# A hybrid layer with sixteen heads and routed experts: queries and keys laid out by six transfers per batch, and the side work of the heads, the scatters and the routing tables on other half steps

## The chip, the core and the metric

One Trainium2 chip, one of its cores. The metric is the device time of one execution in microseconds, the median of several runs. The engines are TensorE (PE, with its weight loads PEld), VectorE (DVE), ScalarE (ACT), GpSimd (POOL) and SyncE (SP), which only issues transfers here.

## What is computed

`x` has 8 batches of 512 rows of 128 numbers, float32. Four residual stages follow each other, with one set of expert weights for both feed-forwards:

```python
x = x + attn_a(layernorm(x))   # chunks of 32 rows: own chunk, and every chunk of the batch
x = x + ffn(layernorm(x))      # 8 experts, the best 2 of each row
x = x + attn_b(layernorm(x))   # 16 heads of 8 over 512 rows, softmax
x = x + ffn(layernorm(x))
```

In `attn_a` the local softmax is over the row's own chunk, and the cross term sums a softmax over each of the 16 chunks; then a projection. `attn_b` is ordinary attention with a head size of 8. `ffn` scales and projects each row to 8 logits, takes the two largest, and adds `weight * (gelu(x @ gate0) * (x @ gate1)) @ down` of those two experts (hidden size 256).

## The kernel before

All five engines run programs written out by hand; only semaphores order them. `res` holds `x` in SBUF throughout.

**Chunk attention** goes batch by batch, with the routing of each batch two batches behind. **The feed-forwards** are sorted by expert: POOL scatters each normalised row to two places of a DRAM array `xs` (`scatter`, 8 indirect transfers per batch), a table made on DVE (`block_table`) says which block of 128 rows belongs to which expert, and SP loads the rows of four blocks, a quad, two quads ahead (`rows_in`). A quad is two **steps** of TensorE: `ff_columns` transposes, `ff_gates` multiplies by the gate weights (three products of high and low parts), ACT makes Gelu, DVE the product (`ff_product`), then `ff_acts` and `ff_down`. DVE copies a quad's rows to `yrow`, SP stores them (`rows_out`), POOL gathers two rows per token of a batch (`gathered`, 8 indirect transfers), and DVE adds them weighted into `res` (`combine`, which can be done in quarters). The first feed-forward has 20 quads in two groups of batches, so 40 steps and two to drain; the second 22 quads in three groups: batches 0 to 3, 4 to 6, and 7. A group's gathers need all its rows stored. `beside(s)` puts other work behind step s: the rest of the chunk stage and its routing ahead, later the first steps of the heads (`ahead_beside`), and in the second the rest of the heads and its routing (`heads_beside`).

**The heads** run 8 batches of 16 steps, with two half steps each; `(s, half)` names one. In each half step TensorE makes two score products (128x512, `score`, six steps ahead, only for the row maxima) and two of keys by queries (`keys`). DVE takes the maxima of the scores (`maxima`), which go into the queries as an extra row, so that ACT's `exponentials` need no shift of their own. In the first half TensorE also adds up the values of the step before (`values`). Three PSUM banks hold scores, three hold key products, one the sums, and bank 7 is for **side work**, one piece at a time: `side_free` waits until the last piece in it was read. Side work closes the batch before (`finish_at`: to rows, normalise, project, add, normalise again, route) and prepares the next (`prepare_at`: normalise, transpose, queries, keys, values), each piece at a half step that is the same number in the program of every engine. Every fourth step `to_rows` transposes a finished group of four heads, and `max_rows` puts maxima into queries.

A batch's queries and keys are split into high and low parts (ACT copies `qh`, `kh`; POOL's `split` makes `ql`, `kl`), and laid out in DRAM in 32 rows per head, each part three times (`heads_out` on SP, per group g of four heads: three transfers of queries, three of keys, 64 KB each). POOL loads a group of queries (256 KB) and of keys (1 MB) back as soon as the same group of the running batch was used:

```python
pool.wait_ge(m[f"placed_{g}"], 16 * COPIES * (b + 1))
pool.dma_start(kp[:, :, g, :], key_rows(g)).then_inc(m[f"k_in_{g}"], 16)
```

TensorE waits for group 0 of the next batch at (10,0), in `group_placed`. POOL's program for a batch is `heads_batch`: the last keys, normalisation of the next batch, its bias, a scatter of 8, `split`, normalisation of the finished batch, then queries and keys and, up to batch 3, a gather of the first feed-forward.

## Time and profile before

| | us |
|---|---|
| median of 3 runs (lowest, highest) | 1036.5 (1034.43, 1038.39) |
| the profiled execution, its own time | 1032.13 |
| its span, first to last instruction | 1030.2 |
| PE busy | 886.2 (86%) |
| DVE busy | 704.8 (68%) |
| ACT busy | 586.2 (57%) |
| POOL busy | 475.9 (46%) |
| chain that ended last: PE, DVE, POOL, DMA | 63%, 18%, 5%, 4% |

The chunk stage ends at some 173 us, the first feed-forward at 321, the heads at 855, the last product of the second feed-forward is at 993. The 40 slices of the page are 25.8 us each; matmul ends are modelled and overlap, so TensorE counts as busy while it streams. "Idle before" on one engine says what released it. Lines L1 to L1806 are those of the kernel before.

### The profile page before, as it was taken

What the parts mean: (1) busy time and instruction counts of PE and PEld (TensorE: products, weight loads), DVE (VectorE), ACT (ScalarE), POOL (GpSimd) and SP (SyncE); (2) the same over time, 40 slices, a digit from 0 to 9 for tenths busy, and PEclk for the clock granted to TensorE, in tenths of its full rate; (3) what the DMA queues carried; (4) which work ended last, traced back from release to release, by engine and by line L of the source; (5) the groups of instructions that cost most, each with busy time, mean ns of one, the idle gap of its engine ahead of it and who ended that gap; (6) DMA issues with size and microseconds to landing.
All of it is one profiled execution on the core that took longest, in us unless ns stands there. A gap on an engine that the chain in (4) does not pass through costs nothing.

```text
span 1030.2 us, 16643 instructions
## 1 busy us (share of the span) xinstructions
PE 886.2 (86%) x4850; PEld 577.0 (56%) x4850; DVE 704.8 (68%) x1808; ACT 586.2 (57%) x1264; POOL 475.9 (46%) x615
## 2 busy tenths in 40 slices
PE   4778776898997999999999999899999998999950
PEld 2345443687885555545555455455455546888840
DVE  3898888556464778777887778877777745555642
ACT  4786764463451477666666666566676665544420
POOL 1557667462561434435448354163251502215565
PEclk9887876799997799999999999999999999999985
DMA  8986001243435335061351623405235102335452
GB/s 299 402 329 247 18 16 36 77 119 88 127 101 169 132 111 191 26 213 65 119 173 44 212 64 118 157 21 192 77 101 174 62 3 60 91 96 136 119 138 69
DMA packets 92838, 128.62 MB, mean 125 GB/s; under 512 B 10768, under 2 KB 63376, under 8 KB 88336
## 3 DMA queue, kind: packets, MB, share of 16 engines
q1 hardware_dynamic: 74480, 68.22, 20.1%
q0 software_dynamic: 17408, 58.74, 18.1%
q8 instruction: 44, 0.72, 0.3%
q10 hardware_dynamic: 864, 0.60, 0.2%
q14 instruction: 42, 0.34, 0.1%
HBM read 71.94 MB, written 59.77 MB: 128 GB/s over the span
## 4 chain that ended last, share of the span: by engine, by line
PE 63%; DVE 18%; POOL 5%; issue 5%; DMA 4%; ACT 3%; SPq 1%; POOLq 0%; DVEq 0%; ACTq 0%
PE banks L1601 10%; PE banks L1633 10%; PE banks L1621 8%; PE banks L1554 7%; PE banks L1334 4%; PE banks L1528 4%; PE banks L1529 4%; PE banks L1530 3%; PE banks L1540 3%; DVE mpad_even L729 3%; DVE mpad_odd L729 3%; PE banks L1340 2%; DMA res<-in_x 2%; POOL ybuf L1171 2%; PE banks L1642 1%
## 5 line engine op out<-in xcount | busy, mean ns | idle before, releaser
L1008 ACT ACTIVATE wstage<-banks 128x512 f32<-128x512 f32 x512 | 273.3, 598 | 141.1 <-PE banks L1621 138.7
L1601 PE MATMUL banks<-room 128*128 128x512 f32 x512 | 230.1, 458 | 22.4 <-issue 8.0
L729 DVE TENSOR_REDUCE mpad_even<-banks 128x1 fp32r<-128x512 f32 x256 | 163.3, 683 | 66.4 <-PE banks L1601 65.8
L1621 PE MATMUL banks<-qpm,room 128*128 128x512 f32 x512 | 202.7, 400 | 1.3 <-ACT wstage L1008 1.2
L729 DVE TENSOR_REDUCE mpad_odd<-banks 128x1 fp32r<-128x512 f32 x256 | 162.8, 682 | 21.3 <-PE banks L1601 20.5
L1171 POOL DMA_INDIRECT ybuf<-ys,yslots x128 | 122.6, 958 | 98.6 <-DMA ys<-yrow 48.2
L1601 PEld LDWEIGHTS banks<-room 128*128 128x128 f32 x512 | 99.7, 195 | 111.7 <-DVE mpad_odd L729 45.2
L1633 PE MATMUL banks<-wstage 128*32 128x512 f32 x1024 | 136.4, 605 | 1.9 <-ACT wstage L1008 1.9
L1154 POOL DMA_INDIRECT xs<-xn_ff,slots x96 | 94.5, 984 | 67.9 <-DVE slots L469 40.7
L697 DVE TENSOR_TENSOR prod<-banks,gel 128x512 f32<-128x512 f32 x84 | 57.9, 689 | 92.2 <-ACT gel L981 92.1
L1621 PEld LDWEIGHTS banks<-qpm,room 128*128 128x128 f32 x512 | 97.2, 191 | 21.4 <-ACT wstage L1008 8.5
L981 ACT ACTIVATE gel<-banks 128x512 f32<-128x512 f32 x84 | 50.3, 599 | 96.9 <-PE banks L1530 96.8
L1554 PE MATMUL banks<-wd,acts 128*128 x672 | 88.7, 275 | 0.5 <-DVE yrow L704 0.2
L1259 POOL DMA_DIRECT2D room<-qd x32 | 18.3, 571 | 138.8 <-DMA kd<-kh 124.1
L1554 PEld LDWEIGHTS banks<-wd,acts 128*128 128x128 f32 x672 | 81.5, 192 | 1.2 <-issue 1.2
L1528 PE MATMUL banks<-wh,xh 128*128 x168 | 74.6, 444 | 0.0
L1529 PE MATMUL banks<-wh,xl 128*128 x168 | 67.2, 400 | 0.0
L1530 PE MATMUL banks<-wl,xh 128*128 x168 | 67.1, 400 | 0.0
L1540 PE MATMUL banks<-ident,prod 128*128 128x128 f32 x336 | 50.9, 274 | 5.2 <-DVE prod L697 4.5
L524 DVE SCALAR_TENSOR_TENSOR res<-ybuf,wtok,res 128x128 f32<-128x128 f32 x128 | 37.9, 345 | 25.1 <-DMA ybuf<-ys,yslots 24.9
L896 ACT ACTIVATE expd<-banks,nmax 128x32 f32<-128x32 f32 x256 | 47.5, 347 | 11.3 <-DVE nmax L555 11.3
L861 ACT ACTIVATE acts<-banks 128x512 f32<-128x512 f32 x84 | 49.7, 592 | 7.3 <-PE banks L1540 7.2
(175 smaller groups left out, 1389.1 us busy)
## 6 DMA issues: line engine op xcount, KB each, us to landing
room<-kd POOLq DMA_DIRECT2D x32, 1024.0 KB, 6.7
xs<-yrow SPq DMA_DIRECT2D x9, 2048.0 KB, 14.5
xin<-xs SPq DMA_DIRECT2D x168, 64.0 KB
ys<-yrow SPq DMA_DIRECT2D x42, 256.0 KB, 2.4
room<-qd POOLq DMA_DIRECT2D x32, 256.0 KB, 4.7
qd<-qh SPq DMA_DIRECT2D x64, 64.0 KB
kd<-kh SPq DMA_DIRECT2D x64, 64.0 KB
res<-in_x SPq DMA_DIRECT2D x8, 256.0 KB, 5.9
```

The lines of the kernel that those rows point to most:

```text
L729: dve.tensor_reduce(mpad[group % 2][:, at % T, hh, ONE:ONE + 1], scored[:, :], AX.X, ALU.max, negate=True).then_inc(m["sc_max"], 1)
L1008: act_e.activation(eb[:, n % EBUFS, h * S:(h + 1) * S], bank[KEY_BANKS[key % 3]][:, :], ACT.Exp, scale=SCALE_B).then_inc(m["st_exp"], 1)
L1154: pool.indirect_dma_start(xs, bass.IndirectOffsetOnAxis(ap=slots[:, col:col + 1], axis=0), routed_rows(n)[:, t, :], None).then_inc(m[f"sca ...
L1171: pool.indirect_dma_start(ybuf[:, n % 2, t * 2 + c, :], None, ys[k], bass.IndirectOffsetOnAxis(ap=yslots[:, col:col + 1], axis=0)).then_in ...
L1528: pe.matmul(to, high, w_high, start=True, stop=False)
L1529: pe.matmul(to, low, w_high, start=False, stop=False)
L1530: last = pe.matmul(to, high, w_low, start=False, stop=True)
L1540: last = pe.transpose(bank[4][:, at:at + P], prod[:, p % 2, k, c * P:(c + 1) * P], ident[:, :])
L1554: last = pe.matmul(to, acts[:, p % 2, (2 * k + c) * P:(2 * k + c + 1) * P], w, start=c == 0, stop=c == 1)
L1601: pe.matmul(bank[SCORE_BANKS[n % 3]][:, :], qp[:, g, t * P:(t + 1) * P], kp[:, hh, g, :], start=True, stop=True).then_inc(m["sc_ps"], 1)
L1621: pe.matmul(bank[KEY_BANKS[n % 3]][:, :], kp[:, hh, g, t * P:(t + 1) * P], qpm[:, g % 2, :], start=True, stop=True).then_inc(m["st_ps"], 1)
L1633: last = pe.matmul(bank[6][32 * hh:32 * hh + 32, :], va[:, t, g * GH + hh, :], eb[:, n % EBUFS, (hh % 2) * S:(hh % 2 + 1) * S], start=t == ...
```

## The change

Copies: `COPIES` 6 becomes 3, as queries and keys now have a semaphore each for the whole batch. `queries_out` and `keys_out` are three transfers each, with all 16 heads in one (128 partitions, 256 KB); for this the key array has one pitch per head (`head_pitch`). Queries go out as soon as `ql` is there. For batch 0 they go out inside the loop over the first feed-forward's quads, ahead of the row loads of the last quads.

Side work: nearly every piece in `finish_at` and `prepare_at` has another half step, in all engines' programs. POOL's batch has its scatter in two halves with `split` and the first queries and keys between them, and closes the finished batch after that. In the first feed-forward routing of the last batch is earlier, the table is cut into three (`block_counts`, `block_starts`, `block_places`), scatter 5 goes ahead of the last normalisation, and the preparation of the heads is three steps earlier. In the second feed-forward two tables are cut, and batches 0 to 4 are combined in two steps each. `ff_begin` makes ACT load Gelu's table ahead of need, and the second feed-forward's first transposes come before the last `values`. The arithmetic stays the same.

The diff, cut to its core:

```diff
-COPIES = 6
+COPIES = 3
...
+COMBINE_STEPS = (28, 32, 35, 39, 43)
+COMBINED = ((8, 0), (8, 1), (9, 1), (10, 0))
...
-        def key_copy(g, c):
-
-            pitch = 32 * GH * S + S
-            rows_of = kd[g * P * GH * S:g * P * GH * S + GH * pitch].rearrange("(h x) -> h x", x=pitch)
-            return rows_of[:, 0:32 * GH * S].rearrange("h (r x) -> h r x", x=GH * S)[:, c * HD:(c + 1) * HD, 0:S]
-
-        def query_copy(g, c):
-            return query_rows(g).rearrange("(h r) s -> h r s", r=32)[:, c * HD:(c + 1) * HD, :]
-
+        def key_copy(c):
+
+            rows_of = kd.rearrange("(n x) -> n x", x=head_pitch)[:, 0:32 * GH * S]
+            return rows_of.rearrange("n (r x) -> n r x", x=GH * S)[:, c * HD:(c + 1) * HD, 0:S]
+
+        def query_copy(c):
+            return qd.rearrange("(n r) s -> n r s", r=32)[:, c * HD:(c + 1) * HD, :]
...
-            def heads_out(b, g):
-
-                of_group = slice(g * 32, (g + 1) * 32)
-                if g == 0:
-                    sp.wait_ge(m["qh_ready"], 2 * b + 2)
-                    sp.wait_ge(m["ql_ready"], 2 * b + 2)
+            def queries_out(b):
+                sp.wait_ge(m["qh_ready"], 2 * b + 1)
+                sp.wait_ge(m["ql_ready"], 2 * b + 1)
                 if b:
-                    sp.wait_ge(m[f"q_in_{g}"], 16 * b)
-                    sp.wait_ge(m[f"k_in_{g}"], 16 * b)
+                    for g in range(G):
+                        sp.wait_ge(m[f"q_in_{g}"], 16 * b)
                 for c, part in enumerate((qh, qh, ql)):
-                    sp.dma_start(query_copy(g, c), part[of_group, :].bitcast(F32)).then_inc(m[f"placed_{g}"], 16)
+                    sp.dma_start(query_copy(c), part[:, :].bitcast(F32)).then_inc(m["q_placed"], 16)
+
+            def keys_out(b):
+                sp.wait_ge(m["qh_ready"], 2 * b + 2)
+                sp.wait_ge(m["ql_ready"], 2 * b + 2)
+                if b:
+                    for g in range(G):
+                        sp.wait_ge(m[f"k_in_{g}"], 16 * b)
                 for c, part in enumerate((kh, kl, kh)):
-                    sp.dma_start(key_copy(g, c), part[of_group, :].bitcast(F32)).then_inc(m[f"placed_{g}"], 16)
+                    sp.dma_start(key_copy(c), part[:, :].bitcast(F32)).then_inc(m["k_placed"], 16)
...
-                if f == 0:
-                    for g in range(G):
-                        heads_out(0, g)
+                    if f == 0 and q == q1 - 4:
+                        queries_out(0)
+                    if f == 0 and q == q1 - 3:
+                        keys_out(0)
                 rows_out(q1 - 2)
                 rows_out(q1 - 1)
                 if f == 0:
                     for b in range(1, B):
-                        for g in range(G):
-                            heads_out(b, g)
+                        queries_out(b)
+                        keys_out(b)
...
+                if s == 7:
                     route_logits(B - 1, bank[7])
                     route_top(B - 1)
-                if s == 9:
+                if s == 8:
                     route_choice(B - 1)
                     route_marks(B - 1)
-                if s == 11:
-                    route_softmax(B - 2)
-                    route_softmax(B - 1)
+                if s == 9:
                     route_regions(B - 1)
                     route_places(B - 1, bank[7])
                     route_slots(B - 1)
+                if s == 10:
+                    route_softmax(B - 2)
+                    route_softmax(B - 1)
+                if s == 11:
+                    block_counts(1, bank[7])
+                if s == 12:
+                    block_starts(1)
                 if s == 13:
-                    block_table(1, bank[7])
+                    block_places(1)
...
-                if at == (4, 0):
+                if at == (6, 0):
                     heads_out(b)
-                if at == (4, 1):
+                if at == (6, 1):
                     dve.wait_ge(m["res_b"], b + 1)
 
                     dve.wait_ge(m["normed2"], b + B)
                     row_statistics(b, b + B, "ff")
-                if at == (5, 0):
+                if at == (7, 0):
...
+                    block_counts(group_of(1, b), bank[7])
+                    if b < B - 2:
+                        block_starts(group_of(1, b))
+                        block_places(group_of(1, b))
...
-                if at == (0, 1):
+                if at == (0, 0):
                     if not at_first(b):
 
                         dve.wait_ge(m["bnormed"], b)
                     dve.wait_ge(m["res_f"], b + 1)
                     row_statistics(b, b + B, "in")
-                if at == (1, 0):
+                if at == (0, 1):
                     moments(b + B, "in")
-                if at == (5, 1):
+                if at == (7, 1):
...
+                if s == 27:
+                    combine(0, 0)
+                if 30 <= s < 34:
+                    combine(0, 1, s - 30)
+                if 36 <= s < 40:
+                    combine(0, 2, s - 36)
                 if s == 28:
-                    combine(0, 0)
-                if 32 <= s < 36:
-                    combine(0, 1, s - 32)
-                if 37 <= s < 41:
-                    combine(0, 2, s - 37)
-                if s == 29:
+                    prepare_at(0, (0, 0))
                     prepare_at(0, (0, 1))
-                    prepare_at(0, (1, 0))
-                if s == 37:
-                    prepare_at(0, (5, 1))
+                if s == 34:
+                    prepare_at(0, (7, 1))
...
+                if s in (1, 14):
+                    block_starts(group_of(1, B - 2 + s // 14))
+                if s in (2, 15):
+                    block_places(group_of(1, B - 2 + s // 14))
                 if s == 13:
                     finish_at(B - 1, (15, 1))
-                if 28 <= s < 44:
-                    combine(1, (s - 28) // 4, s % 4)
-                if s in (44, 45):
-                    combine(1, 4, 2 * (s - 44))
-                    combine(1, 4, 2 * (s - 44) + 1)
+                for b, first in enumerate(COMBINE_STEPS):
+                    if s in (first, first + 1):
+                        combine(1, b, 2 * (s - first))
+                        combine(1, b, 2 * (s - first) + 1)
...
+            def ff_begin(f):
+
+                act_e.activation(warm[:, :], consts[:, 0, 0:1], ACT.Gelu_apprx_tanh)
+                ff_high(FF_QUADS[f][0])
...
+            def query_high(b):
+                act_e.wait_ge(m["qv_ready"], b * 2 + 1)
+                if b:
+                    act_e.wait_ge(m["q_placed"], 16 * COPIES * b)
+                copy(qh[:, :], qv[:, :]).then_inc(m["qh_ready"], 1)
+
             def prepare_at(b, at):
-                if at == (2, 1):
+                if at == (2, 0):
                     act_e.wait_ge(m["bxt_ps"], b + 1)
                     copy(xt["in"][:, :], bank[7][:, :]).then_inc(m["bxt_ready"], 1)
-                if at in ((3, 1), (4, 1)):
-                    n = at[0] - 3
+                if at in ((3, 0), (3, 1)):
+                    n = at[1]
+                    if n == 1:
+                        query_high(b)
                     act_e.wait_ge(m["bqkv_ps"], b * 3 + n + 1)
                     act_e.activation((qv, kv)[n][:, :], bank[7][:, :], ACT.Identity, bias=hbias[:, n:n + 1],
                                      scale=cols[:, 4:5]).then_inc(m["qv_ready"], 1)
                 if at == (4, 0):
-                    act_e.wait_ge(m["qv_ready"], b * 2 + 1)
-                    if b:
-                        for g in range(G):
-                            act_e.wait_ge(m[f"placed_{g}"], 16 * COPIES * b)
-                    copy(qh[:, :], qv[:, :]).then_inc(m["qh_ready"], 1)
-                if at == (5, 0):
                     act_e.wait_ge(m["qv_ready"], b * 2 + 2)
                     if b:
-                        for g in range(G):
-                            act_e.wait_ge(m[f"placed_{g}"], 16 * COPIES * b)
+                        act_e.wait_ge(m["k_placed"], 16 * COPIES * b)
...
             scatter(4)
+            scatter(5)
             deviation(B - 1, "ff")
             shift(B - 1, "ff")
             route_scale(B - 1)
-            for b in range(5, B):
-                scatter(b)
+            scatter(6)
+            scatter(7)
...
-                if i == 0:
-                    gathered(0, 3)
                 if i >= 2:
-                    scatter(B + i - 2)
+                    scatter(B + i - 2, 0, T)
                 if prepare:
                     split(i + 1)
+                    for g in range(G - 1):
+                        queries_in(i + 1, g)
+                        if g == 0:
+                            keys_in(i + 1, 0)
+                if i >= 2:
+                    scatter(B + i - 2, T, 2 * T)
                 if finish:
                     finish_normalised(i - 1)
                 if prepare:
+                    keys_in(i + 1, 1)
...
-                if at == (1, 0):
+                if at == (0, 1):
                     to_rows(b, G - 1)
-                if at == (3, 0):
+                if at == (1, 1):
...
-                if at == (4, 0):
+                if at == (5, 1):
...
-                if at == (13, 0):
+                if at == (13, 1):
...
-                if at == (2, 1):
+                if at == (2, 0):
...
-                if at in ((3, 1), (4, 1)):
+                if at in ((3, 0), (3, 1)):
...
-                if at == (5, 1):
+                if at == (7, 0):
...
-                    if at in ((5, 0), (9, 0), (13, 0)):
+                    if at in ((4, 1), (8, 1), (12, 1)):
...
+                for n, at in {30: (2, 0), 31: (3, 0), 32: (3, 1), 34: (7, 0)}.items():
+                    if s == n:
+                        prepare_at(0, at)
...
+            pe.wait_ge(m["st_exp"], B * STEPS * GH - 2)
+            ff_columns(FF_QUADS[1][0])
```

How the order moves on the engines. First TensorE, in a batch of the heads, half steps (2,0) to (2,1) (L1601 and L1621 are scores and keys, L1633 values, L1334 transposes, L1608 and L1610 `max_rows`). Before:

```order
L1633 MATMUL banks<-wstage 32x512 x4
L1601 MATMUL banks<-room 128x512
L1621 MATMUL banks<-qpm,room 128x512
L1601 MATMUL banks<-room 128x512
L1621 MATMUL banks<-qpm,room 128x512
L1334 MATMUL banks<-ident,xn_in 128x128 x4
L1608 MATMUL banks<-room,identr 128x512
L1610 MATMUL banks<-identr,mpad_odd 128x128 x4
```

and in the changed kernel, whose lines are some 32 higher:

```order
L1665 MATMUL banks<-wstage 32x512 x4
L1366 MATMUL banks<-ident,xn_in 128x128 x4
L1633 MATMUL banks<-room 128x512
L1653 MATMUL banks<-qpm,room 128x512
L1633 MATMUL banks<-room 128x512
L1653 MATMUL banks<-qpm,room 128x512
L1640 MATMUL banks<-room,identr 128x512
L1642 MATMUL banks<-identr,mpad_odd 128x128 x4
```

The transposes of the next input went ahead of the two pairs that stood before them, so `max_rows` follows four products later.

SP at the end of the first feed-forward. Before, from the loads of quad 19 on (L344 row loads, L349 `rows_out`, L319 queries, L321 keys):

```order
L344 DMA xin<-xs 128x128
L325 TENSOR_LOAD table
L344 ISA
L344 DMA xin<-xs 128x128
L349 DMA ys<-yrow 128x4x128 x3
L319 DMA qd<-qh 4x8x512 x2
L319 DMA qd<-ql 4x8x512
```

and in the changed kernel, from the last load of quad 18 on (L349, L354, L317 and L326 are the same four):

```order
L349 DMA xin<-xs 128x128
L354 DMA ys<-yrow 128x4x128
L317 DMA qd<-qh 16x8x512 x2
L317 DMA qd<-ql 16x8x512
L330 TENSOR_LOAD table
L349 ISA
L349 DMA xin<-xs 128x128
```

The layout came behind all row loads; now the queries stand between the loads of quad 18 and of quad 19.

POOL in a batch of the heads, from the split to the first keys. Before (L1237 and L1239 the split, L1100 to L1136 the finished batch's normalisation, L1259 queries, L1272 keys):

```order
L1237 TENSOR_TENSOR ql<-qt,qh 128x512
L1239 TENSOR_TENSOR kl<-kt,kh 128x512
L1100 TENSOR_TENSOR rstd_ff<-mv_ff,consts 128x4
L1102 TENSOR_TENSOR rstd_ff<-rstd_ff,consts 128x4
L1116 TENSOR_TENSOR rs<-rstd_ff 128x4
L1116 TENSOR_TENSOR rs<-rs,mv_ff 128x4
L1116 TENSOR_TENSOR rs<-rs,consts 128x4
L1118 TENSOR_TENSOR rs<-rs,consts 128x4
L1134 TENSOR_TENSOR xn_ff<-res,mv_ff 128x512
L1136 TENSOR_TENSOR xn_ff<-xn_ff,rstd_ff 128x512
L1248 TENSOR_TENSOR wstage<-v,rows 128x4x4x8
L1259 DMA room<-qd 128x512
```

and in the changed kernel (L1264 bias, L1184 scatter, L1268 and L1270 split, L1290 queries, L1303 keys, L1130 on the normalisation):

```order
L1264 TENSOR_TENSOR res<-res,rows 128x512
L1184 DMA xs<-xn_ff,slots 39936x128 x4
L1268 TENSOR_TENSOR ql<-qt,qh 128x512
L1270 TENSOR_TENSOR kl<-kt,kh 128x512
L1290 DMA room<-qd 128x512
L1303 DMA room<-kd 128x2048
L1290 DMA room<-qd 128x512 x2
L1184 DMA xs<-xn_ff,slots 39936x128 x4
L1130 TENSOR_TENSOR rstd_ff<-mv_ff,consts 128x4
```

The loads went ahead of the normalisation, with half of the scatter behind them.

## Rows read from the trace of the kernel before

**Rows 1.** Windows of the span: us, busy us of each engine, granted clock, DMA share, GB/s

```profile
410.00:475.00 65.00, 61.51 (x340) 34.22 (x339) 50.84 (x128) 43.04 (x81) 25.96 (x35) 1.00 0.34 114
```

**Rows 2.** TensorE in order of time: start, us, line, tiles, [idle before, releaser]

```profile
240.88 0.66 PE L1540 MATMUL banks<-ident,prod 128*128 128x128 f32 x4 [2.20 <-DVE prod L697]
...
328.01 9.51 PE L1601 MATMUL banks<-room 128*128 128x512 f32 x16 [7.18 <-DMA room<-kd]
...
509.78 0.47 PE L1601 MATMUL banks<-room 128*128 128x512 f32 x1 [1.08 <-issue]
...
669.59 0.80 PE L1601 MATMUL banks<-room 128*128 128x512 f32 x1 [3.57 <-DVE mpad_odd L729]
```

**Rows 3.** Waits: who for whom: us in total, times, longest us

```profile
PE banks L1601 <- issue: 8.0, 7, 1.4
...
PE banks L1608 <- ACT xt_in L861: 4.8, 7, 0.7
...
PE banks L1354 <- DVE abd L738: 4.7, 7, 0.7
...
PE banks L1334 <- POOL xn_in L1136: 2.9, 7, 0.4
```

**Rows 4.** DVE in order of time, first and last of the table's 17 operations

```profile
234.68 0.28 DVE L486 TENSOR_TENSOR above<-banks,grid 128x128 bf16<-128x128 f32 x1
...
239.44 0.19 DVE L510 SCALAR_TENSOR_TENSOR yslots<-yoff,within 128x32 uint32<-128x32 f32 x1
```

**Rows 5.** POOL in order of time, the gathers at the end

```profile
992.31 1.06 POOL L1171 DMA_INDIRECT ybuf<-ys,yslots  x1 [1.78 <-DVE res L524]
...
1021.24 0.95 POOL L1171 DMA_INDIRECT ybuf<-ys,yslots  x1 [0.31 <-issue]
```

**Rows 6.** POOL in order of time, end of the first feed-forward

```profile
287.89 0.20 POOL L1100 TENSOR_TENSOR rstd_in<-mv_in,consts 128x4 f32<-128x4 f32 x1 [1.97 <-DVE mv_in L396]
...
302.16 0.95 POOL L1171 DMA_INDIRECT ybuf<-ys,yslots  x1 [0.30 <-issue]
```

**Rows 7.** SP's queue in order of time

```profile
293.29 3.44 SPq L344 DMA_DIRECT2D xin<-xs  x4
...
494.43 1.21 SPq L319 DMA_DIRECT2D qd<-qh  x2
...
973.59 20.87 SPq L349 DMA_DIRECT2D ys<-yrow  x5
```

**Rows 8.** The page's list of DMA issues: KB each, median us to landing

```profile
ys<-yrow SPq DMA_DIRECT2D x42, 256.0 KB, 2.4
```

**Rows 9.** The chain that ended last, in order of time: start, us, what

```profile
304.72 0.44 PE banks L1334 x4
...
316.00 2.67 DMA kd<-kh
...
319.84 8.03 DMA room<-kd
```

**Rows 10.** Windows at the start of the heads

```profile
328.00:338.50 10.50, 9.51 (x16) 4.55 (x16) 9.65 (x16) 0.00 (x0) 2.12 (x4) 0.50 0.94 306
...
345.00:348.40 3.40, 3.40 (x9) 2.60 (x8) 3.07 (x5) 1.88 (x4) 0.31 (x1) 0.52 0.78 254
```

**Rows 11.** Window of a batch in which only the copies of 64 KB ran

```profile
494.60:501.50 6.90, 6.90 (x41) 3.98 (x41) 5.92 (x12) 4.08 (x9) 5.77 (x9) 1.00 0.22 80
```

**Rows 12.** POOL in order of time in the same batch

```profile
501.52 0.57 POOL L1272 DMA_DIRECT2D room<-kd  x1
...
510.38 0.54 POOL L1259 DMA_DIRECT2D room<-qd  x1 [8.29 <-DMA kd<-kh]
```

**Rows 13.** ACT in order of time, in a batch and in the second feed-forward

```profile
490.73 0.78 ACT L1037 ACTIVATE kt<-banks,hbias,cols 128x512 f32<-128x512 f32 x1 [0.30 <-PE banks L1693]
...
858.47 1.28 ACT L981 ACT_TABLE_LOAD   x1
...
859.76 0.60 ACT L981 ACTIVATE gel<-banks 128x512 f32<-128x512 f32 x1
```

72 lines of the change are left out of this document (34 added, 38 removed).

## The prediction

> **What bounds the kernel now.** I read the stages first, then the waits, then each engine in order of time where the change touches it. In a batch of the heads TensorE is busy 61.5 of 65 us [rows 1]: it is the bound there, and only its gaps can be won. So I look for its gaps, and for what the end waits for.
>
> Between the stages TensorE stands 7.18 us until the first keys have landed [rows 2]. In the heads four waits come back in seven batches each [rows 3]: for the next batch's first keys (8.0 us in all; the row says "issue", but the wait written there in the code is for the transfers), for the copied input columns (4.8), for DVE's normalised values (4.7) and for POOL's normalised rows (2.9). One batch loses 3.57 us more, behind a block table on DVE [rows 2]. In the first feed-forward one gap of 2.20 us ends with a product [rows 2] that came after 17 table operations on DVE [rows 4]. At the end POOL is the chain: three batches of gathers run unbroken from 992.31 to 1022.2 us, and the first of them had waited for DVE's combining [rows 5].
>
> **Part 1, first feed-forward (−2.2, then +2.7).** The table of the second group is cut over steps 11, 12 and 13. It took DVE from 234.68 to 239.6, 4.9 us between two products [rows 4] that are some 3 us apart; the pieces, by their operations, are 1.2, 2.4 and 1.3 us, and TensorE asks for a product over 1 us after it is ready. The 2.2 us go. Gelu's table, loaded earlier here, lay beside matmuls, and the scatter put ahead of the last normalisation feeds loads that came in time: nothing for both.
>
> The new cost is on SP: the query copies stand ahead of the row loads of quad 19 and wait for `ql`. POOL waited 1.97 us for the moments before it normalised at 287.89, and its gathers ended at 303.1 [rows 6]. DVE now takes the moments a step earlier, so POOL does without that wait: gathers end at 301.2, `ql` (1.3 us) at 302.5. Three issues of 0.62 (two took 1.21) and four row loads in 3.44 [rows 7] put the last load's issue at 307.2, landing at 309.1 (1.9 us: my estimate, a little under the 2.4 of a 256 KB store [rows 8]). TensorE took those rows at 304.72 [rows 9]; now 1.8 us of key and value matmuls and 0.4 us of waiting for `xn_in` lie ahead: 306.9. That is a stall of 2.2, **2.7 us** with the 0.4 (bounds 0 and 5).
>
> **Part 2, start of the heads (−7.2).** On the scale of before, the key copies are issued by 310.2 and land 2.7 us after the last issue, as before [rows 9], so at 312.3; the first load of keys took 8.03 us [rows 9] and lands by 321, when the stage's last product is due. All 7.2 us go. The maxima behind it, 9.5 us [rows 2], stay. I take the clock there to be halved as before, 0.50 between 328.0 and 338.5 and 0.52 up to 348.4 [rows 10]: the matmuls are spaced alike. Parts 1 and 2: 2.2 + 7.2 − 2.7 = **6.7 us won**.
>
> **Part 3, seven batches of heads (−12).** While only the 24 copies of 64 KB ran, the 16 DMA engines were busy 22%, at 80 GB/s [rows 11]. The first keys could be asked for at 501.52 and TensorE went on at 509.78 [rows 12]. Six copies of 256 KB take 3.7 us to issue instead of 15, one of this size lands in 2.4 us [rows 8], and `kl` is done 2 to 4 us earlier: the keys are in memory by 497 and loaded by 505, where TensorE asks at 508. The 8.0 go. A half step now lies between the input's transposes and their use: 4.8 go. Transposes to rows move to (12,1), positions to (13,1): 4.7 go. For POOL's rows both sides move half a step, and the moments no longer stand behind a normalisation: half of it, 1.5. Sum 19.0.
>
> Against it: ACT gets columns, copies and sums within steps 3 and 4, twice 0.78 [rows 13] and three of some 0.6, with four pairs of exponentials of 1.09 together 7.8 us, in which TensorE has 7.9 of work; and the transposes to rows now ask for the sums half a step (0.93 us) after the last product, where the copy takes 0.60 and starts and ends some 0.1 late. I take 0.7 us per batch (bounds 0 and 1.5). DVE has a combining quarter or the values in nearly every half step from (7,1) to (10,0), 0.6 more than its two maxima, with three score banks to even it out: 0.3 us in the five batches that combine. 7 × 0.7 + 5 × 0.3 = 6.4; 19.0 − 6.4 rounds to **12 us** (bounds 3 and 20). The 3.57 us of the one batch stay: its table is not moved.
>
> POOL now waits for all six copies, issues four scatters (5.1 us) and only then normalises (5.3 us). By the times above its rows are ready at 509.0, and TensorE asks at 510.2 for the transposes at (10,0). I take 0; this is what is late next.
>
> **Part 4, second feed-forward (−1.8).** Its first transposes come before the last values, and Gelu's table is loaded after the last exponential instead of at 858.47 [rows 13]. The gates start 1.0 us earlier, gel another 0.45, less 0.4 for group 3's table, now beside steps 1 and 2: 1.1. Group 4's table in two pieces frees a gap of 0.7. The Trainium skill (ScalarE: Activation LUTs, What ACT_TABLE_LOAD costs) states 1.28 us for the load and 1.38 for a drain; by that this part would win 1.4 more. The trace agrees with 1.28 and shows gel 0.01 us behind the load, so no drain; the row decides.
>
> **Part 5, the end (−6).** Batches 0 to 4 are combined in two steps each, not four. POOL's gathers of batches 2 to 5 waited for that, the fifth until 992.31 [rows 5]. Now the second can start two steps of 2.95 us earlier, the third after step 33 (963), and the fourth when the rows of group 3 are stored: issued at 973.6 [rows 7], landed 2.4 later [rows 8], 976.2. From there four batches of 10.0 us each (29.9 for three [rows 5]) end at 1016.2: **6.0 us** earlier (bounds 3 and 7).
>
> **The sum.** 6.7 + 12 + 1.8 + 6.0 = 26.5 us. It is made against the profiled execution, 1032.13 us with a span of 1030.2, which lies 4.4 below the median of 1036.5; taken off the median: **1010.0 us**.
>
> **Rivals.**
> A. The clock stays up. TensorE now comes into the maxima without a stand. If the granted clock holds at 2.4 GHz, the mask matmuls and the nine until 348.4 at 0.43 instead of 0.23 us save 2.3 more: 1007.7. For: it was full until 320.8. Against: with the same spacing of matmuls it did not rise for 10 us [rows 10]. The Trainium skill (TensorE: Matmul & The Clock Gate, Part 1) lets the clock follow how busy the engine was, and an engine that is never idle keeps it: by that A would hold. Chance 0.15.
> B. The heads gain nothing: ACT's crowding, DVE's combining and POOL's margin of 1.2 us take back the 12 as well, 1.7 us more per batch. 14.5 won, 1022.0. For: all three margins are about 1 us. Chance 0.18.
> C. Six copies are no faster than 24, the first keys still come late: 8.0 less, 18.5 won, 1018.0. Against: 22% busy engines. Chance 0.09.
> D. Slower. POOL's order becomes the chain: each batch waits at (10,0) for rows that POOL normalises only after all copies have landed and four scatters are issued. To lose by 5.2 us against before, six batches must lose 31.7, 5.3 each; with 1.2 of margin the copies must land 6.5 us later than 497. A wait for copies that ran beside a key load did last 8.29 us [rows 12], so it can be; but now only a short query load runs beside them. At 5.3 it is 1041.8, at 7 each 1052. Chance 0.03.
>
> **The numbers.** The forecast has 0.55. Within 0.5% (5.2 us, about what a measurement of this kernel can tell) is no change. The high end takes in B and C, 1023; the low end the heads at 20 and A's 2.3, 36.8 won, 1000. Faster 0.93, same 0.04 (B at its worst), slower 0.03 (D).
>
> **What would show it.** Right: no 7 us before the first scores, no 1.1 us before the next batch's first score, batches of 63 us instead of 64.6; a stall of about 2 us at step 36; 4.8 and 4.7 of rows 3 gone; gathers unbroken over the last four batches. Wrong: a new wait for `tcol` or `xn_ff` of over 1 us per batch, scores waiting for DVE in steps 8 to 10, or row loads more than 5 us late.

## The result, and the profile after

| | before | changed |
|---|---|---|
| median of the runs beside each other, us | 1036.5 | 994.5 |
| lowest and highest | 1034.4, 1038.4 | 990.4, 996.5 |
| ratio, 95% interval | | 0.959 (0.955 to 0.963) |
| profiled execution, span, us | 1030.2 | 994.6 |

The change wins 42.0 us by the medians and 35.6 by the two profiled spans. The forecast was 26.5 (1010.0, range 1000 to 1023): right in sign, too small by more than its range. Where the 35.6 us lie, taken between the same instructions in both traces (all on TensorE but for the last):

| from the start of the span to | before | after | won in this stretch | forecast |
|---|---|---|---|---|
| second quad's transposes, first feed-forward | 182.4 | 184.0 | -1.6 | 0 |
| last 16 products of that stage | 318.8 | 325.0 | -4.6 | -0.5 |
| first product of keys and queries | 345.1 | 346.1 | +5.2 | +7.2 |
| last two of them, 511 later | 851.4 | 822.2 | **+30.2** | +12 |
| last 16 products of the second feed-forward | 991.0 | 960.9 | +1.0 | +1.8 |
| end | 1030.2 | 994.6 | +5.4 | +6.0 |

So the heads gave two and a half times what was forecast, and everything ahead of them together lost 1.0 where 6.7 had been forecast.

TensorE's waits after the change, in the form of [rows 3] (the last row is POOL's). Line numbers are those of the changed kernel from here on, and differ by a few in the kernels of the experiments:

```profile
PE banks L1366 <- DMA xin<-xs: 13.0, 3, 6.7
...
PE banks L1633 <- DVE mpad_odd L748: 5.5, 7, 3.6
...
PE banks L1633 <- DVE mpad_even L748: 3.1, 1, 3.1
...
POOL room L1303 <- DMA kd<-kh: 23.0, 7, 6.9
```

All four rows of [rows 3] are gone: the heads have no wait for the first keys, `xt_in` or `abd`, and for `xn_in` one of 0.9 us in the first feed-forward is left. What is new stands ahead of the heads. One batch in windows, the columns as in [rows 1]:

```profile
463.90:524.30 60.40, 60.26 (x339) 34.16 (x338) 50.55 (x125) 42.67 (x81) 34.07 (x43) 1.00 0.41 131
```

TensorE is busy 60.26 of 60.40 us: no gap is left in this batch, and it takes 4.2 us less than one before (64.6). And TensorE in order of time at the end of the first feed-forward, where it stands for over 3 us twice:

```profile
310.99 1.11 PE L1366 MATMUL banks<-ident,xin 128*128 128x128 f32 x4 [3.40 <-DMA xin<-xs]
...
324.95 2.05 PE L1586 MATMUL banks<-wd,acts 128*128 x16 [0.24 <-DVE yrow L723]
...
330.81 7.97 PE L1633 MATMUL banks<-room 128*128 128x512 f32 x13 [3.10 <-DVE mpad_even L748]
```

The first is the foreseen stall at step 36. The last is not in the forecast. It answers to the 7.18 us of [rows 2]: the keys are there, three scores are made, but the maxima behind them come late. DVE in order of time says why:

```profile
324.01 0.69 DVE L723 COPY yrow<-banks 128x512 f32<-128x512 f32 x1
...
329.46 0.69 DVE L723 COPY yrow<-banks 128x512 f32<-128x512 f32 x1 [4.23 <-DMA ys<-yrow]
330.07 9.65 DVE L748 TENSOR_REDUCE mpad_even<-banks 128x1 fp32r<-128x512 f32 x16
```

DVE's last copy of rows needs its half of `yrow` back, whose store landed 10.1 us after its issue. First the times of the stores of `yrow` from 300 to 340, then the DMA engines in a window (their share and GB/s are the last columns):

```profile
DMA to landing us min/median/max: 2.3/3.2/10.1
```

```profile
320.00:327.00 7.00, 6.68 (x51) 5.94 (x50) 3.21 (x8) 2.73 (x5) 5.48 (x6) 1.00 1.10 389
```

The 16 DMA engines are full: three key loads of 1 MB and three query loads of 256 KB were issued from 315 on.

### The profile page after: what moved, and what is told of

It reads as the page before. It is cut to its first block, busy times and chain, and to the rows that moved or that the text cites. A ratio compares the mean times of both kernels' runs of the same rounds, so it can differ in the third digit from the quotient of the medians.

```text
span 994.6 us, 16504 instructions
## 1 busy us (share of the span) xinstructions
PE 879.9 (88%) x4850; PEld 580.8 (58%) x4850; DVE 708.2 (71%) x1808; ACT 585.6 (59%) x1266; POOL 475.5 (48%) x615
## 4 chain that ended last, share of the span: by engine, by line
PE 65%; DVE 14%; POOL 7%; DMA 4%; issue 4%; ACT 3%; SPq 2%; POOLq 0%; DVEq 0%; ACTq 0%
PE banks L1633 12%; PE banks L1665 12%; PE banks L1653 10%; PE banks L1586 5%; POOL ybuf L1201 5%; DVE mpad_odd L748 3%; PE banks L1366 3%; PE banks L1561 3%; PE banks L1560 3%; PE banks L1562 3%; PE banks L1572 3%; DMA res<-in_x 2%; PE banks L1372 2%; PE banks L1725 1%; DMA ys<-yrow 1%
## 5 line engine op out<-in xcount | busy, mean ns | idle before, releaser
L1633 PE MATMUL banks<-room 128*128 128x512 f32 x512 | 230.8, 458 | 9.0 <-DVE mpad_odd L748 5.5
L748 DVE TENSOR_REDUCE mpad_odd<-banks 128x1 fp32r<-128x512 f32 x256 | 163.2, 684 | 27.4 <-PE banks L1633 26.0
L1633 PEld LDWEIGHTS banks<-room 128*128 128x128 f32 x512 | 98.3, 192 | 111.7 <-DVE mpad_odd L748 52.7
L1184 POOL DMA_INDIRECT xs<-xn_ff,slots x96 | 94.4, 983 | 61.0 <-DVE slots L475 33.5
L1303 POOL DMA_DIRECT2D room<-kd x32 | 18.4, 575 | 96.1 <-PE banks L1653 69.9
L536 DVE SCALAR_TENSOR_TENSOR res<-ybuf,wtok,res 128x128 f32<-128x128 f32 x128 | 43.0, 389 | 19.6 <-DMA ybuf<-ys,yslots 19.5
```

Source lines behind the costliest of these rows:

```text
L748: dve.tensor_reduce(mpad[group % 2][:, at % T, hh, ONE:ONE + 1], scored[:, :], AX.X, ALU.max, negate=True).then_inc(m["sc_max"], 1)
L1184: pool.indirect_dma_start(xs, bass.IndirectOffsetOnAxis(ap=slots[:, col:col + 1], axis=0), routed_rows(n)[:, t, :], None).then_inc(m[f"sca ...
L1633: pe.matmul(bank[SCORE_BANKS[n % 3]][:, :], qp[:, g, t * P:(t + 1) * P], kp[:, hh, g, :], start=True, stop=True).then_inc(m["sc_ps"], 1)
```

## The experiments

Two measures stand beside the medians. **Heads** is the time from the first to the last product of keys and queries in the profile, 506.7 us before, 476.5 after; **gaps** is the sum of TensorE's idle time in it, 29.0 and 6.5. They are needed because the stretch ahead is uneven: from the second quad's transposes to the first `ff_down` of the first feed-forward, the same instructions in all these kernels took 11.3 to 15.7 us in the fifteen profiles, with the granted clock rising at different points. The medians of two kernels that differ by under 3 us therefore say little.

### Half steps, copies and POOL's order

Three parts of the change meet in the heads: six copies, other half steps on TensorE, ACT and DVE, and another order on POOL. Each was undone alone and with another; of the eight combinations only 24 copies with the old half steps and POOL's new order was not run. First the half steps (here the transposes of the input, the queries and keys, DVE's statistics, and the transposes to rows; the others in the same way):

```diff
-                if at == (2, 0):
+                if at == (2, 1):
...
-                if at in ((3, 0), (3, 1)):
+                if at in ((3, 1), (4, 1)):
...
-                if at == (6, 1):
+                if at == (4, 1):
...
-                    if at in ((4, 1), (8, 1), (12, 1)):
+                    if at in ((5, 0), (9, 0), (13, 0)):
```

> The changed kernel, with the side work of the heads (TensorE, ScalarE, VectorE, the combining steps too) back on the half steps of the kernel before; the six copies and GpSimd's order stay. In the heads the changed kernel has TensorE gaps of 6.5 us in all where the kernel before had 29.0, and its matmuls need 7 us less beside that. Theory 1 (the half steps took the waits away, and each wait that goes frees some 0.2 us more than its row shows): the waits for xn_in 0.43, xt_in 0.68, abd 0.67 and mpad_even 0.35 come back in seven batches, 2.1 us and four times 0.2, so 2.9 per batch, 20 us: 1014. Theory 2 (what the rows show is all a wait costs): 2.1 x 7 = 15: 1009. Rival (the copies made nearly all of it): under 6 us, below 1000.

Measured: 1031.4 us, heads 512.7. That is more than either theory. Two of its waits:

```profile
PE banks L1367 <- POOL xn_ff L1167: 12.2, 5, 3.3
...
PE banks L1641 <- ACT xt_in L886: 4.8, 7, 0.7
```

The four small waits are back at their old sizes (`xt_in` 0.69, `abd` 0.67, `xn_in` 0.42 and `mpad_even` 0.33 in the fourth batch), and there is a new one, for `xn_ff`: rival D of the forecast, in a kernel it was not written for. So part of what this run lost belongs to POOL's order.

Then the 24 copies, with the half steps and POOL's order of the change:

```diff
                 for c, part in enumerate((qh, qh, ql)):
-                    sp.dma_start(query_copy(c), part[:, :].bitcast(F32)).then_inc(m["q_placed"], 16)
+                    sp.dma_start(query_copy(g, c), part[of_group, :].bitcast(F32)).then_inc(m[f"placed_{g}"], 16)
```

> The changed kernel with the 24 copies of 64 KB of the kernel before in place of the six of 256 KB, issued group by group behind both splits; all else stays. Theory (the copies decide the wait for the first keys): a gap of 1.1 to 1.3 us with some 0.2 of lost overlap ahead of the first score of seven batches, 9 to 10 us; at the start of the heads the first keys come late as before, but the stall of 3.4 us at step 36 goes, about 0 to +3: 1004 to 1008. Rival (the queries and keys are ready so much earlier by the half steps that 24 copies would do as well): heads unchanged, 990 to 996.

Measured: 1081.9 us, heads 553.3, slower than before by 45. Both theories are far off. TensorE's largest wait in the heads, and POOL's queue in one batch:

```profile
PE banks L1362 <- POOL xn_ff L1162: 65.3, 6, 12.5
```

```profile
509.24 0.59 POOL L1286 DMA_DIRECT2D room<-qd  x1 [6.44 <-DMA kd<-kh]
509.84 0.57 POOL L1299 DMA_DIRECT2D room<-kd  x1
518.47 0.54 POOL L1286 DMA_DIRECT2D room<-qd  x1 [8.06 <-DMA kd<-kh]
522.18 0.54 POOL L1286 DMA_DIRECT2D room<-qd  x1 [3.16 <-DMA kd<-kh]
```

POOL now loads queries and keys ahead of half a scatter and the normalisation. With 24 copies it stands 6.4, 8.1 and 3.2 us for them, and normalises at 531 to 533 what TensorE asks for at 522.3. Here the copies were also issued ahead of the last quads' stores. DVE waited 15.9 us for one of them and TensorE 16.2 us for DVE, and the heads began 10.6 us later.

The same with POOL's order as before:

```diff
-                if i >= 2:
-                    scatter(B + i - 2, 0, T)
+                if i >= 2:
+                    scatter(B + i - 2)
                 if prepare:
                     split(i + 1)
-                    for g in range(G - 1):
-                        queries_in(i + 1, g)
-                        if g == 0:
-                            keys_in(i + 1, 0)
-                if i >= 2:
-                    scatter(B + i - 2, T, 2 * T)
                 if finish:
                     finish_normalised(i - 1)
                 if prepare:
+                    values_placed(i + 1, 0)
+                    queries_in(i + 1, 0)
+                    keys_in(i + 1, 0)
...
```

> As the run with 24 copies (1081.9), and GpSimd's order in the heads as in the kernel before: all eight scatters, both splits, the normalisation for the feed-forward, and only then the loads of queries and keys. Theory (the 87 us of that run were no price of copies as such but of GpSimd's in-order queue: it waited for the last copy ahead of the normalisation, and TensorE stood 11 us per batch for xn_ff): the 11 us per batch go, the wait of 1.1 to 1.3 us for the first keys comes in their place: 1000 to 1008. Rival (24 copies load the engines' queues enough to slow everything): over 1040.

Measured: 1056.5 us, heads 531.0. The wait for `xn_ff` is gone, but the one for the first keys is 4.3 to 5.9 us in each of six batches (5.3 in the mean), not 1.1 to 1.3. The expectation was wrong again, and the next run shows why. It has only POOL's order undone; six copies and new half steps are kept:

> The changed kernel, six copies and new half steps, with GpSimd's order in the heads as in the kernel before. Theory 1 (the order matters only with slow copies; the keys are in memory early enough either way): 993 to 996. Theory 2 (the early key load needs the new order: with four scatters more and a normalisation ahead of it, 10 us of GpSimd, the first keys come late again): a gap of 1 us or more ahead of the first score of seven batches, 1001 to 1015.

Measured: 1028.3 us, heads 509.5. That is the mechanism of theory 2, above its range: TensorE waits 2.6 to 3.6 us for the first keys in six batches and 1.3 in another. The granted clock fell behind most of these stands, and TensorE is busy 12 us longer in the heads than in the changed kernel. POOL in order of time, in this kernel, then in the changed one:

```profile
489.44 1.29 POOL L1270 TENSOR_TENSOR kl<-kt,kh 128x512 fp32r<-128x512 f32 x1
498.02 0.20 POOL L1130 TENSOR_TENSOR rstd_ff<-mv_ff,consts 128x4 f32<-128x4 f32 x1 [7.28 <-DVE mv_ff L402]
...
504.45 0.57 POOL L1303 DMA_DIRECT2D room<-kd  x1
```

```profile
483.10 1.29 POOL L1270 TENSOR_TENSOR kl<-kt,kh 128x512 fp32r<-128x512 f32 x1 [1.51 <-ACT kh L886]
486.52 0.59 POOL L1290 DMA_DIRECT2D room<-qd  x1 [2.12 <-DMA qd<-ql]
489.61 0.57 POOL L1303 DMA_DIRECT2D room<-kd  x1 [2.50 <-DMA kd<-kh]
```

The new half steps bring DVE's moments for the feed-forward, `mv_ff`, at (7,0) where they came at (5,0). In POOL's old order the key load stands behind the normalisation that needs them, so POOL waits 7.28 us with the load in its queue: asked for 15.0 us after `kl` was begun, not 6.5.

The fourth corner, six copies and all else in the heads as before:

> As the run with the half steps of before (1031.4), and GpSimd's order in the heads as in the kernel before. That run had the four waits of 2.1 us per batch back, and besides one for xn_ff of 0.9 to 3.3 us, since GpSimd normalised late. Theory: the wait for xn_ff goes and what is left is the price of the half steps alone, 2.9 us per batch (2.1 of gaps and four times 0.2), 20 us: 1014 to 1017. Rival (the price of the half steps is only the 2.1 of the rows): 1009.

Measured: 1010.3 us, heads 498.9. The median alone would speak for the rival; the heads do not. In each full batch TensorE waits for `xt_in` 0.7, `abd` 0.7, `xn_in` 0.4, `mpad_even` 0.35 and twice 0.14 for `mpad_odd`, and no longer for keys; against the changed kernel the heads are 22.4 us longer, 14.9 of it gaps. (In its profile the first `ff_down` came 7.1 us earlier than in the changed kernel, 3.3 of it by the unevenness above and the rest in the chunk stage, where the two kernels do the same, and so the medians differ by 15.9 only.) The heads of all seven kernels, the first row being the kernel before, which differs outside the heads too:

| copies | half steps | POOL's order | heads | gaps |
|---|---|---|---|---|
| 24 | before | before | 506.7 | 29.0 |
| 6 | before | before | 498.9 | 21.4 |
| 6 | before | new | 512.7 | 33.8 |
| 6 | new | before | 509.5 | 27.4 |
| 24 | new | before | 531.0 | 43.3 |
| 24 | new | new | 553.3 | 71.1 |
| 6 | new | new | **476.5** | 6.5 |

Six copies alone win 7.8 us, the 8.0 of [rows 3]; 7.6 of it are gaps, so this wait cost no more than its row. Behind them, new half steps alone lose 10.6 and the new order alone 13.8; both together win 22.4. None of the three is a part that could be priced by itself.

### What a wait costs beside its row

From before to after, the gaps account for 22.4 of the 30.2 us in the heads. To see the rest, one wait was put back alone, by the transposes of the input on TensorE and their copy on ACT, their use staying at (3,0):

```diff
-                if at == (2, 0):
+                if at == (2, 1):
```

> The changed kernel with the transposes of the next batch's input a half step later, at (2,1), on TensorE and ScalarE, and their use for the queries at (3,0) as now: the wait for xt_in is back alone, a row of some 0.68 us in seven batches. Theory 1 (a wait costs its row and some 0.2 us of lost overlap between matmuls): heads longer by 7 x 0.88 = 6.2 us in the profile. Theory 2 (a wait costs its row): 4.8. Rival (TensorE makes it up within the batch, since VectorE or ScalarE bound the next steps): under 2.

Measured: 1003.7 us, heads 482.9, so 6.4 longer. (The medians are 9.2 apart; in the profile 2.1 of that lie ahead of the heads.) The wait and one batch:

```profile
PE banks L1640 <- ACT xt_in L886: 5.8, 7, 0.8
```

```profile
528.50:590.00 61.50, 60.57 (x339) 34.19 (x339) 50.91 (x125) 42.76 (x81) 34.02 (x43) 1.00 0.41 129
```

The wait's row is 0.82 us here, 5.8 in all, and five batches are 1.1 us longer each (60.4 to 61.5, and the like), the first 0.9: TensorE is also busy 60.6 us and not 60.3. That is theory 1, 0.25 us beside the row. The sixth, the one with a block table, is no longer than in the changed kernel, for another reason (below), and so the sum is 6.4 and not 7.5. By the trace dense matmuls of 0.39 us follow each other at 0.23, so each starts 0.16 us before the one ahead ends; after a wait that overlap is lost. From before to after, 40 gaps fewer (52 and 12) make 22.4 us of rows and 7.8 of busy time, 0.2 each in the mean. It is a mean: seven of the gaps are those for the keys, of 0.9 to 1.4 us, and with six copies alone they went while busy time fell by 0.2 us in all. What was won beside the rows came with the short gaps, and in the first batch with 3.2 us less at the slower clock.

A longer stand can cost more. In the batch that makes a block table TensorE stands 3.58 us, before and after. Behind it, in the changed kernel:

```profile
652.00:655.40 3.40, 3.40 (x15) 1.15 (x12) 3.37 (x13) 1.63 (x3) 1.22 (x2) 0.50 0.00 0
```

TensorE runs at 1.2 GHz there, at 2.4 ahead of the stand, and the batch is busy 61.8 us, not 60.2. It need not be so: with the wait for `xt_in` put back TensorE stood 3.57 us at the same place, until 657.5, and the clock did not fall (1.00 of full, the last column but two):

```profile
655.00:665.00 10.00, 7.12 (x39) 3.74 (x40) 9.23 (x28) 4.35 (x8) 4.21 (x6) 1.00 0.12 47
```

That batch was busy 60.6 us, like its neighbours, and for that it was no longer than in the changed kernel in spite of the wait put back. So the same stand cost some 1.5 us more in one kernel and nothing in the other, and no run shows what decides it. Behind the stall at step 36 the clock is low again, as this window of the changed kernel shows:

```profile
311.00:313.00 2.00, 2.00 (x7) 1.81 (x8) 0.23 (x1) 0.60 (x1) 0.00 (x0) 0.50 1.04 320
```

### The start of the heads

The query copies moved behind the last row loads on SP:

```diff
-                    if f == 0 and q == q1 - 4:
-                        queries_out(0)
                     if f == 0 and q == q1 - 3:
+                        queries_out(0)
                         keys_out(0)
```

> The changed kernel with the three query copies on SP's queue behind the row loads of quad 19 and not ahead of them. The stall of 3.4 us in the first feed-forward goes. Theory 1 (the stage's steps are the path): all of it and the overlap lost with it is won, 4.7 us, 990. Theory 2 (the first maxima are bound by VectorE's last copy of rows, which waits for a store that lands only when the key loads beside it are through, 10.1 us after its issue): the copies and the key loads are issued some 4 us earlier too, so the store lands earlier, and the gain is 3 to 5 us, 990 to 991.5, with a wait of 1 to 3 us still ahead of that copy. Rival (the key loads don't move, so the store lands at 329 as before): under 1 us, 994.

Measured: 990.45 us (988.5 to 991.5), 4.0 less than the changed kernel: theory 2; theory 1 has the same time but no wait. The stall is gone. From the transposes of `prod` in step 13 to the last 16 products, the stage took 81.1 us and not 86.0, so the stall had cost 4.9: its row of 3.40, and the slower clock behind. The wait for the store remains, and TensorE stands 3.56 us for it:

```profile
321.54 0.69 DVE L722 COPY yrow<-banks 128x512 f32<-128x512 f32 x1 [4.68 <-DMA ys<-yrow]
```

Now only the key loads held back:

```diff
                 elif g == 0:
                     pool.wait_ge(m["tsum_ready"], B * 2)
+                elif g == 1:
+                    pool.wait_ge(*stored_rows(FF_QUADS[0][1] - 3))
```

> The changed kernel; on GpSimd's queue the key load of the second group waits until the rows of quad 17 are stored, and all behind it with it. Theory (the three key loads of 1 MB filled the DMA engines at 400 GB/s while that store of 256 KB waited among them): the store lands 2 to 4 us after its issue and not 10.1, VectorE's last copy starts at 326.9 with TensorE's last product and not at 329.5, the heads start 2.5 us earlier: 992. Rival 1 (the store is slow for another reason, its wait stays): 994.5. Rival 2 (the keys of the second group now come too late for step 4, or POOL's gathers behind them hold the last key load): slower by 1 to 4 us, 996 to 998.

Measured: 996.0 us (993.8 to 997.7), no gain by the medians, and at the edge of rival 2. But no wait for keys came up in the heads, which took as long as in the changed kernel, and in the profile the mechanism holds:

```profile
328.34 0.69 DVE L723 COPY yrow<-banks 128x512 f32<-128x512 f32 x1 [1.32 <-PE banks L1588]
```

The copy waits for TensorE's product and not for the store, whose longest landing is now 6.7 us and not 10.1. From the last 16 products to the copy are 2.1 us, 4.5 in the changed kernel: 2.4 won, in a run whose stage ended 1.3 later. What is won is smaller than the medians can show.

### The other parts

The combining steps of the second feed-forward as before:

> The changed kernel with the combining steps of the second feed-forward as before, batches 0 to 3 in four steps each from step 28, batch 4 in two. Between the end of TensorE's last product and the end of the kernel the change won 5.2 us in the profiles. Theory (GpSimd's gathers of the second to fifth batch waited for VectorE's combining): all of it is lost, 999.5 to 1000. Rival (the gathers are bound by the stores of the rows, which come earlier anyhow): under 2 us, 996.

Measured: 1000.5 us, 6.1 more. That is the theory, and the forecast's 6.0 for this part. In the changed kernel POOL's gathers run unbroken over the last four batches, and the wait ahead of them ends with the store and no longer with DVE as in [rows 5]:

```profile
946.56 0.94 POOL L1201 DMA_INDIRECT ybuf<-ys,yslots  x1 [3.94 <-DMA ys<-yrow]
...
985.29 0.94 POOL L1201 DMA_INDIRECT ybuf<-ys,yslots  x1 [0.30 <-issue]
```

The first block table in one piece again, in step 12:

> The changed kernel with the block table of the second group in the first feed-forward in one piece on VectorE again, in step 12. Between the products of steps 12 and 13 the change had won 4.4 us in the profile, of which the row of the gap shows 2.2. Theory 1 (a gap of 2.2 us comes back, and 0.2 to 2 us of overlap or slower clock with it): the stage's first half loses 2.2 to 4.4 us, the end of the kernel as much: 997 to 999. Theory 2 (later stalls of the stage, for the row loads behind the query copies, take it up): under 1 us, 995.

Measured: 997.5 us (993.1 to 1001.3), 3.1 more. The gap is back, at 0.99 us. From the transposes of `prod` in step 12 to those in step 14 are 7.5 us, 5.9 in the changed kernel and 8.3 before. That is 1.6 us shown by the trace; the rest is within the unevenness.

The second feed-forward begun as before:

> The changed kernel with the start of the second feed-forward as before: its first transposes behind the last values, Gelu's table loaded with the first gates. From the last key matmul to the steady steps of that stage the change won 1.2 us in the profiles. Theory (half by the transposes, half by the table): 1 to 1.5 us lost, 995.5 to 996. Rival (by the Trainium skill, ScalarE: Activation LUTs, What ACT_TABLE_LOAD costs, the load has a drain of 1.38 us in front too): 2 to 3 us lost, 997.

Measured: 997.2 us (991.3 to 1000.5); the runs overlap those of the changed kernel. In the profiles the stretch from the last product of keys and queries to the last 16 products of the stage is 140.6 us (820.6 to 961.2), 138.4 in the changed kernel (822.5 to 960.9): 2.2 lost, the size of the rival and not its cause. By the Trainium skill (ScalarE: Activation LUTs, What ACT_TABLE_LOAD costs) a drain of 1.38 us comes with the load. The trace shows none on either side: in the changed kernel ACT loads the table 0.02 us behind its last exponentials and goes on 0.02 us behind the load:

```profile
822.78 1.08 ACT L1037 ACTIVATE wstage<-banks 128x512 f32<-128x512 f32 x2 [0.77 <-PE banks L1653]
823.88 1.28 ACT L1014 ACT_TABLE_LOAD   x1
825.18 0.20 ACT L1014 ACTIVATE warm<-consts 128x1 f32<-128x1 f32 x1
```

Undone, TensorE stood 2.02 us ahead of the last values and then 1.58 for DVE's low parts of the first columns. In the changed kernel it still stands 2.10 us, ahead of the first transposes, but the other stand is 0.18. From the last product of keys and queries to the first gate product are 5.5 us and not 6.8; for the rest, the granted clock is back at full by 829.5 in the one and by 831.0 in the other.

### A faster version

Three edits together: both of those at the start of the heads, and the third group's block table in three pieces over the next batch:

```diff
...
-                    if b < B - 2:
-                        block_starts(group_of(1, b))
-                        block_places(group_of(1, b))
+                if 1 <= b < B - 1 and last_of(1, b - 1) and at == (1, 1):
+                    block_starts(group_of(1, b - 1))
+                if 1 <= b < B - 1 and last_of(1, b - 1) and at == (3, 0):
+                    block_places(group_of(1, b - 1))
...
```

> The changed kernel with three edits together: the query copies behind the last row loads (alone 990.45), the key load of the second group held until the rows of quad 17 are stored, and the block table of the third group in three pieces, the counts where they are, the starts and the places in half steps (1,1) and (3,0) of the next batch. Theory: the second takes the 2.2 us that VectorE's last copy of rows still waits, the third the gap of 3.58 us in one batch and the 1.5 us that this batch is longer beside it (61.8 against 60.2 us of busy TensorE): 990.5 - 2.2 - 5.0 = 983. Rival (VectorE has no room in the next batch: the pieces make gaps of their own): 3 of the 5 are lost again, 986 to 988.

Measured: 983.4 us (980.7 to 986.2), ratio 0.948 (0.944 to 0.952), the theory's number in sum. But the table's part did not hold: it made a stand of 2.36 us of its own and the batch still took 64.8 us. So its pieces went where DVE has room, into the last batch (the diff is against the kernel with three edits):

```diff
-                if 1 <= b < B - 1 and last_of(1, b - 1) and at == (1, 1):
-                    block_starts(group_of(1, b - 1))
...
+                if b == B - 2 and at == (1, 1):
+                    block_starts(group_of(1, 0))
...
```

> As the run with three edits (983.4), but the starts and places of the third group's block table wait until the last batch of the heads, half steps (1,1) and (3,0), where VectorE does no combining and is busy 33 of 52 us; the counts stay. In that run the starts in the next batch took VectorE 4.3 us and TensorE stood 2.36 us, and the batch had 62.1 us of busy time where its neighbours have 60.2. Theory 1 (stand and longer busy time belong together: after a stand the clock is lower for a while): both go, 2.4 + 1.9 - a stand of under 0.5 for the counts: the batch takes 60.5 and not 64.8 us, 979.5. Theory 2 (only the stand's row is won, the longer busy time has another cause): 981. Rival (the piece makes its stand in the last batch instead): 983.

Measured: 983.0 us (977.1 to 983.8), ratio 0.947 (0.940 to 0.955). The batch in question:

```profile
635.50:696.10 60.60, 60.27 (x337) 33.90 (x336) 49.20 (x122) 42.76 (x81) 26.30 (x35) 1.00 0.39 122
```

It takes 60.6 us and is busy 60.3: with the stand its extra busy time went too, as theory 1 has it for the batch. But the last batch is 1.2 longer for it, with a stand of 0.68 us, as the rival has it, and the median is the rival's. The heads are 473.0 and not 475.7; the medians can't tell the two versions apart, but both beat the changed kernel by 11 us.

## Why the prediction was wrong in size, point by point

- **Part 3, the heads, "−12" (measured 30.2)** is the step that failed. Its list of waits was right: "19.0" gross, and the rows show 22.4 gone. The 3.4 more are half of `xn_in`, taken as staying, and short waits for `mpad_even` and `mpad_odd` (0.35 and twice 0.14 a batch), which were in no term. Two sizes were wrong. "0.7 us per batch" for ACT's crowding and "0.3 us" for DVE's combining, 6.4 in all, measured next to none: in the third to fifth batch 0.15 us of gaps is left, in the seventh none, and 0.8 in the first and second. And every wait was priced by its row alone; the busy time that went with them, 7.8 us in all, had no term. The run with one wait shows 0.25 us of it for a wait of 0.8. The remaining 0.6 is a slip: 19.0 less 6.4 is 12.6, which the forecast rounds to 12. 3.4, 6.4, 7.8 and 0.6 make up the 18.2 between 12 and 30.2.
- **"Batches of 63 us instead of 64.6"**: 60.3.
- **"The 3.57 us of the one batch stay"**: right, 3.58. In the changed kernel the slower clock behind came on top.
- **Part 2, start of the heads, "All 7.2 us go"**: they went, as a wait for keys, and 3.1 us for the maxima came in their place. The forecast asked when the keys land but not what nearly four megabytes, loaded earlier, would meet: the store that DVE's last copy waits for.
- **Part 1, "+2.7"** for the query copies on SP: the stall came where foreseen, with 3.40 us for 2.2. SP went on with the row loads at 305.56, 1.0 us behind the last query copy, issued the last at 308.13 (forecast 307.2), and TensorE took its rows at 310.99, 2.9 us later, for 1.9 forecast. With the clock behind it the price was 4.9. Its bounds, 0 and 5, held that.
- **Part 1, "−2.2"** for the table: 2.4 by the step, right. Stretches without a change in them, −1.6 and −1.8 at the start of the stage, are unevenness and nobody's gain or loss.
- **Part 2's clock**: right, and rival A is out. In the version with three edits TensorE came into the maxima after a stand of only 0.68 us, and these are its windows before and around the fall of the clock:

```profile
322.00:326.00 4.00, 3.27 (x7) 1.30 (x7) 4.00 (x8) 0.00 (x0) 3.09 (x4) 1.00 1.02 329
326.00:330.00 4.00, 3.90 (x7) 1.63 (x6) 4.00 (x8) 0.00 (x0) 3.09 (x5) 0.57 0.66 205
```

  At full clock TensorE is busy 3.27 of 4 us, with some 0.1 us between matmuls that DVE spaces, and the granted clock falls all the same. The Trainium skill (TensorE: Matmul & The Clock Gate, Part 1) would have an engine that is never idle keep it; TensorE waits between these matmuls, so the trace does not speak against the page, but the forecast's reading by A does not hold.
- **Part 4, "−1.8"**: 1.0 over the stage, of which the start alone is 2.2; some 1.2 is lost again in the steps behind it, which no run took apart. **Part 5, "−6"**: 5.4 in the profile, 6.1 by the run that undoes it.
- **"POOL's margin … I take 0"**: right for this kernel: in one batch `xn_ff` was ready at 502.46 and its transposes began at 503.83, a margin of 1.4 us for the 1.2 of the forecast. The runs show how narrow that is: with either the copies or the half steps of before, the wait of rival D is there.
- **The range.** Its low end took "the heads at 20", the gross sum of the rows, as the most they could give. That was no bound: it left out what rows don't show.

## What to carry to other kernels

- A wait's row is its least price. Count the waits as well as their microseconds: here the short ones cost some 0.2 us more each, while those for the first keys cost just their rows. The two stands of 3.4 and 3.6 us cost some 1.5 more each where the clock fell behind them, which it did not do in every run.
- Before earlier transfers are booked as a gain, list what else is on the DMA engines then, and who waits for it. A small store beside megabytes of loads can become the new wait.
- In an engine's in-order queue a moved step and the order around it are one edit. Two right halves (half steps, GpSimd's order) each lost 11 to 14 us alone and won 22 together.

## What was not expected of the hardware

- **Two operations of VectorE took three times as long beside GpSimd.** In the version with three edits the table's starts ran from 644.45 to 648.8, 4.3 us for 2.4. The kinds of `past` (least, median, longest of five):

```profile
L502 DVE TENSOR_TENSOR past<-upto,grid x5: 270/470/1331, 125.0 to 864.2; 1x320 bf16<-1x320 f32 x3, 1x256 bf16<-1x256 f32 x1, 1x128 bf16<-1x128 f32 x1
...
L505 DVE TENSOR_TENSOR jump<-past,gap x5: 270/470/1471, 125.9 to 864.7; 1x320 bf16<-1x320 bf16 x3, 1x256 bf16<-1x256 bf16 x1, 1x128 bf16<-1x128 bf16 x1
```

  The long ones fell beside GpSimd's operations of 1.04 to 1.27 us on 128x512 elements (643.28 to 647.34). With the table in another batch the longest were 0.48 and 0.47. The Trainium skill (SBUF — State Buffer, SBUF: two separate sides) says that VectorE, in operations with two inputs in SBUF, and GpSimd share a pair of ports, which one of the two holds for a whole instruction while the other is blocked. The trace agrees: GpSimd's operations at 644.40 and 646.07 had begun just ahead of the two, with 1.0 and 1.1 us left, and the two took 0.9 and 1.0 us more than elsewhere. The reduction between them, with one input, took its usual 0.47 us.
- **A store of 256 KB took 10.1 us to land beside loads of 4 MB from another queue**, and 2.3 at the median. The Trainium skill (DMA: Bandwidth & Descriptors, Queues, rings and completion order) lets each DMA engine take packets of its queues by turns. The trace is in line with that where packets differ in size: beside the loads, from 318 to 331, SP's hardware queue moved 1056 packets with 0.52 MB and POOL's software queue 1070 with 4.05 MB. As many packets, but an eighth of the bytes.
